# FP4 feed-forward stages: the gated tile's division by its block scales moves to GpSimd, and its rounding one tile later

**Trace summary.** The page is one execution under the profiler, slowest core; times in us unless marked ns, Lnnn a source line. Parts: engine busy times, 40 slices in busy tenths (PEclk is TensorE's granted clock), DMA queues, the critical chain, the costliest instruction groups (busy, mean ns, idle before and its releaser), DMA issues. The chain is left out here.

```text
span 2817.4 us, 42261 instructions
## 1 busy us (share of the span) xinstructions
PE 2208.8 (78%) x11395; PEld 1396.7 (50%) x11396; DVE 1910.2 (68%) x3818; ACT 866.3 (31%) x1671; POOL 831.2 (30%) x831
## 2 busy tenths in 40 slices
PE   1788896668898857888867688888888977488885
PEld 1455665335565655667633233333333356366664
DVE  5799966028899676667965466666666627666687
ACT  1111212001221222333334235445455533233332
POOL 1344431004444356555300200000000014555551
PEclk9999985558999858999989789999999995599998
DMA  4000000200000141222323532232232005222234
GB/s 146 1 0 0 0 1 0 36 9 1 0 0 0 53 159 57 78 78 88 114 63 88 107 45 30 42 47 32 38 46 38 11 1 161 73 78 78 76 113 139
DMA packets 105554, 149.90 MB, mean 53 GB/s; under 512 B 19110, under 2 KB 75724, under 8 KB 104908
## 3 DMA queue, kind: packets, MB, share of 16 engines
q1 hardware_dynamic: 85696, 98.14, 15.2%
q0 software_dynamic: 17472, 48.80, 5.4%
q10 hardware_dynamic: 2252, 1.29, 0.2%
HBM read 100.71 MB, written 47.20 MB: 53 GB/s over the span
## 5 line engine op out<-in xcount | busy, mean ns | idle before, releaser
L1742 DVE TENSOR_REDUCE t_nm<-ps 128x1 f32<-128x512 f32 (+3 forms) x768 | 396.7, 553 | 179.0 <-PE ps L1824 114.3
L1804 ACT ACTIVATE t_E<-ps 128x1024 f32<-128x1024 f32 (+3 forms) x384 | 305.8, 810 | 290.2 <-PE ps L1848 193.0
L1311 PE MATMUL ps<-m_w,m_xT 128*128 (+1 forms) x1248 | 348.1, 414 | 1.1 <-issue 1.1
L1821 PE MATMUL ps<-t_Ks,t_Qs 96*128 96x512 bf16 (+3 forms) x768 | 250.3, 352 | 80.9 <-DVE t_nm L1742 39.2
L567 PE MATMUL ps<-wdT,f_hT 128*128 128x256 f32 (+1 forms) x768 | 218.7, 433 | 61.7 <-DVE X L472 59.7
L1311 PEld LDWEIGHTS ps<-m_w,m_xT 128*128 128x128 f32 x1248 | 223.0, 190 | 56.4 <-issue 5.9
L1821 PEld LDWEIGHTS ps<-t_Ks,t_Qs 96*128 96x128 bf16 x768 | 73.4, 99 | 314.4 <-DVE t_nm L1742 266.4
L567 PEld LDWEIGHTS ps<-wdT,f_hT 128*128 128x128 f32 (+1 forms) x768 | 156.8, 214 | 120.2 <-issue 89.8
L1845 PE MATMUL ps<-t_Qs,t_Ks 98*128 98x512 bf16 (+3 forms) x768 | 207.7, 337 | 6.7 <-DMA t_Qs<-t_mT 5.1
L1331 PE MATMUL ps<-m_w,m_hT 128*128 (+1 forms) x1248 | 202.5, 298 | 0.3 <-DVE m_hT L1410 0.3
L494 POOL TENSOR_TENSOR f_h<-f_h,f_hmagic 128x704 f32<-128x704 f32 x64 | 109.4, 1710 | 297.4 <-DVE f_h L182 297.4
(11 more groups left out here) (272 smaller groups left out, 4076.6 us busy)
## 6 DMA issues: line engine op xcount, KB each, us to landing
m_yl<-m_picked_out SPq DMA_DIRECT2D x64, 256.0 KB, 2.8
m_raw<-in_L_ffn_rw SPq DMA_DIRECT2D x48, 256.0 KB, 3.2
t_parts<-t_qkv_part SPq DMA_DIRECT2D x64, 192.0 KB, 2.8
t_Qs<-t_parts SPq DMA_DIRECT2D x96, 128.0 KB, 4.3
t_Ks<-t_parts SPq DMA_DIRECT2D x96, 128.0 KB, 6.8
m_rows<-m_xn SPq DMA_DIRECT2D x16, 512.0 KB, 4.2
m_xg<-m_rows POOLq DMA_DIRECT2D x64, 128.0 KB
X<-in_L_attn_x SPq DMA_DIRECT2D x4, 1024.0 KB, 14.2
```

Source lines behind the costliest of these rows:

```text
L1311: last = nc.tensor.matmul(ps[:, H1 + u, :], xT[:, u, kx, k, :], of_expert(w1, kw, e, k), start=n == 0, stop=n == 3 * DC - 1)
L1742: nc.vector.tensor_reduce(dst, ps[:, MAXB + k % 2, 0:n], AX_X, ALU.max, negate=True).then_inc(max_ok, 1)
L1804: nc.scalar.activation(E[:, s % NPB, :, 0:n], ps[:, bank:bank + 2, 0:n], ACT.Exp, scale=float(HD) ** -0.5).then_inc(e_ok, 1)
L1821: last = nc.tensor.matmul(o[:, 0:n], Qs[0:STACK, c, h, qb * P:(qb + 1) * P], Ks[0:STACK, c, h, k0:k0 + n], start=True, stop=not diag)
```

**Old kernel.**

| what | before |
|---|---|
| time, median of 3 (lowest, highest) | 2822.08 us (2821.21, 2822.6) |
| the profiled execution, its span | 2819.43 us, 2817.4 us |
| VectorE busy in 140 to 340 us, five windows of 40 us | 36.95, 36.84, 36.88, 36.81, 36.87 us |
| TensorE busy in the same windows | 35.12, 35.49, 35.46, 35.63, 35.50 us |
| GpSimd busy in the same windows | 16.95, 17.49, 17.49, 17.49, 17.48 us |
| granted TensorE clock in each of them | 0.96 |
| VectorE, one gated tile: gate product, block maximum, scale, reciprocal | 0.88, 0.89, 0.21, 0.43 us |
| VectorE, its two mask operations (L177, L180) and the add (L182) | 0.53, 0.53, 0.89 us |

**Reference program.**

```python
def fp4_quant_dequant(x):                      # blocks of 16 along the last axis
    xb = x.reshape(shape[:-1] + (shape[-1] // BLOCK, BLOCK))
    scale = jnp.max(jnp.abs(xb), axis=-1, keepdims=True) / 6.0
    scale = jnp.maximum(scale, jnp.float32(1e-12))
    xn = xb / scale
    idx = jnp.searchsorted(_MID, jnp.abs(xn))
    q = _GRID[idx] * jnp.sign(xn) * scale
    return q.reshape(shape)
...
gate = fp4_linear(x, w_gate)
y = fp4_linear(x, w_up)
h = jax.nn.silu(gate) * y
return fp4_linear(h, w_down)
...
x = x + 0.5 * _L0_ffn_ref(_layernorm(x, axis=-1), L0_ffn_w_gate, L0_ffn_w_up, L0_ffn_w_down)
x = x + _L0_attn_ref(_layernorm(x, axis=-1), L0_attn_W, L0_attn_b)
x = x + 0.5 * _L0_ffn_ref(_layernorm(x, axis=-1), L0_ffn_w_gate, L0_ffn_w_up, L0_ffn_w_down)
```

**Modification.** fp4_scale for h now also multiplies the reciprocal by TIE, a factor just under one that fp4_divide had applied. GpSimd multiplies h by that reciprocal (h_divide), and VectorE rounds it (round_h) in the following step. The waits and the order in a step follow: VectorE does round_h(n+1), then make_h(n+2); GpSimd does h_finish(n+1), then h_divide(n+2). TensorE and ScalarE are as before.

```diff
@@ -391,6 +391,7 @@
         x_turned, x_stored = sem("x_turned"), sem("x_stored")
         gate_ok, up_ok, silu_ok, h_ok, h_round, h_quant = map(
             sem, ("gate", "up", "silu", "h", "h_round", "h_quant"))
+        h_scaled, h_div = map(sem, ("h_scaled", "h_div"))
         h_turned, h_stored, down_ok, x_added = map(sem, ("h_turned", "h_stored", "down", "x_added"))
         xn_flat = xn[:, :, :].rearrange("p t d -> p (t d)")
         block = ctx.enter_context(nc.Block())
@@ -439,12 +440,13 @@
                                         ps[:, UP:UP + 2, 0:FH], ALU.mult).then_inc(h_ok, 1)
                 nc.vector.drain()
                 s = hs[:, buf, :, :]
-                fp4_scale(nc, h[:, buf, :], HB, s[:, 0, :], s[:, 1, :], s[:, 2, :], tie=False)
-                nc.vector.drain()
+                fp4_scale(nc, h[:, buf, :], HB, s[:, 0, :], s[:, 1, :], s[:, 2, :]).then_inc(h_scaled, 1)
+
+            def round_h(n, buf, first_two=False):
+
+                dve.wait_ge(h_div, n + 1)
                 if not first_two:
                     dve.wait_ge(h_quant, n - 1)
-                fp4_divide(nc, h[:, buf, :], HB, s[:, 2, :])
-                nc.vector.drain()
                 fp4_round_up(nc, h[:, buf, :], hmagic[:, buf % 2, :]).then_inc(h_round, 1)
 
             if first:
@@ -454,9 +456,10 @@
             x_rounding(0)
             dve.sem_inc(h_turned, 1)
             x_stats(1)
-            make_h(0, 0, True)
+            make_h(0, 0)
             x_normalise(1, 2)
-            make_h(1, 1, True)
+            round_h(0, 0, True)
+            make_h(1, 1)
 
             def step(n, g, s, end):
                 j = s % GT
@@ -464,6 +467,8 @@
                     x_rounding(g + 1)
                 if j == 2 and has(g, 2):
                     x_stats(g + 2)
+                if exists(n, 1):
+                    round_h(n + 1, (s + 1) % 4, isinstance(n, int) and n == 0)
                 if exists(n, 2):
                     make_h(n + 2, (s + 2) % 4)
                 if j == 2 and has(g, 2):
@@ -495,13 +500,18 @@
                 nc.gpsimd.drain()
                 fp4_times(nc.gpsimd, h[:, buf, :], HB, hs[:, buf, 1, :]).then_inc(h_quant, 1)
 
+            def h_divide(n, buf):
+                pool.wait_ge(h_scaled, n + 1)
+                fp4_times(nc.gpsimd, h[:, buf, :], HB, hs[:, buf, 2, :]).then_inc(h_div, 1)
+
             rstd(0)
             x_divide(0)
             x_rescale(0)
             rstd(1)
+            h_divide(0, 0)
+            x_divide(1)
             h_finish(0, 0)
-            x_divide(1)
-            h_finish(1, 1)
+            h_divide(1, 1)
 
             def step(n, g, s, end):
                 j = s % GT
@@ -509,8 +519,10 @@
                     x_rescale(g + 1)
                 if j == 2 and has(g, 2):
                     rstd(g + 2)
+                if exists(n, 1):
+                    h_finish(n + 1, (s + 1) % 4)
                 if exists(n, 2):
-                    h_finish(n + 2, (s + 2) % 4)
+                    h_divide(n + 2, (s + 2) % 4)
                 if j == 2 and has(g, 2):
                     x_divide(g + 2)
             turns(pool, step)
```

**Effect.** Change in run time: +0.83%.

| | before | after |
|---|---|---|
| median of 10 runs each (lowest, highest) | 2818.59 us (2805.38, 2822.6) | 2842.73 us (2830.38, 2852.94) |
| the profiled execution, its span | 2819.43 us, 2817.4 us | 2830.38 us, 2828.2 us |
| ratio after to before, 95% interval | | 1.0083 (1.0062 to 1.0105) |
| first to last silu of the first FP4 stage | 310.37 us | 322.99 us |
| the same of the second | 313.29 us | 323.27 us |

The two stages lost 12.6 and 10.0 us. Some 14 steady groups of 1.76 us each give 24.6 us, and the medians stand 24.1 us apart. The two profiled executions are only 10.8 us apart in span, since the stages between and behind the FP4 ones ran faster in the one of after (227.8 us from the last silu of the first FP4 stage to the first of the second, against 233.2 before); the medians and the groups are what to compare.

What follows compares the result with a forecast made beforehand. The prediction took VectorE, with hardly any slack, to bound the steady FP4 loop; walking one group through its durations gave 4 us more, over some 14 groups +56 us: 2878 us, range 2825 to 2905 us.

Steps and rivals of the forecast that it cites:

- What bounds the stage before: Steady FP4 loop: VectorE works some 92% of the stage; TensorE's 4.51 us idle ends with VectorE's late residual add.
- The mask operations blocked by the x divide and the x rescale: VectorE's rounding of h: first mask operation lands on GpSimd's x divide (+1.7 us), next round's second on x rescale (+1.8).
- The scales of the next tile run into the finish: VectorE's scales of the next tile meet GpSimd's 1.7 + 1.4 us finish, about +1.3 us each, two or three of four tiles.
- The normalisation and the x rounding lose about 3 us of blocking: On VectorE, the normalisation and the x rounding shed about 3 us of the blocking they had before the change.
- the prediction's walk: Following one steady group of four tiles through the predicted durations: about 44.9 us instead of 40.9, 4 us more.
- The finish ends about 5 us after TensorE wants the tile: At the step with x_rounding, rounding one step later makes the finish about 5 us late for TensorE; before, ready long before.
- The rival: Fast operations mostly slip between GpSimd's, finish never last: 3 us off each of 14 groups, 42 us, 2780 us; faster: chance 0.17.

**Why the prediction was right in direction and wrong in size.**

The main cause of the loss: the change puts VectorE's rounding of h right behind two points at which it has just handed the next group's x to GpSimd. In two of four tiles a mask operation (one of the two short operations that begin the rounding) then has to sit out a 1.93 us GpSimd product and takes 2.09 us instead of 0.53, and TensorE waits at the end of both chains. With the two x products cut to 16 of 1024 columns (the rest of x neither divided nor multiplied back) a group of four tiles took 39.6 us instead of 42.67 and the kernel 2786.7 us instead of 2842.7; the same cut in the kernel before moved it by 7.9 us only and left its group at 40.8 us. The hand-overs of a finish one step later cost less than the wait they replaced: with the cut, TensorE waited 3.8 us per group for the finish, where it had waited 4.5 us for the residual add.

- **Forecast slower, 2878 us (2825 to 2905), measured 2842.7 us.** The direction was right and the time lies in the range, but the loss is 24 us where 56 were forecast: 1.76 us per group instead of 4.0, over the same 14 groups. The steps that failed are the two mis-sized terms below: VectorE's scales beside GpSimd's finish, and the late finish in the step with the x rounding.
- **What bounds the stage before** (VectorE, by way of a 4.5 us wait of TensorE for the residual add behind the normalisation): right. That wait fell to 0.18 us, and in the kernel with the cut x products, where nothing replaced it in full, the change gained 19 to 22 us.
- **The mask operations blocked by the x divide and the x rescale, +1.7 and +1.8 us**: right in place, 1.57 us each measured. Shrinking the two products took 3.1 us off each group.
- **The scales of the next tile run into the finish, +1.3 us each in two or three of four tiles**: this is a term that was mis-sized. The scale operation (L152) was taken to wait for the end of the whole finish. It took 0.19 us: it started 0.04 us before the second of the finish's two products, behind the end of the first. Only the tie multiply behind it was blocked, 0.71 us instead of 0.19, in two of the four tiles: 1.04 us per group where 2.6 to 3.9 were put. That the scale operation came up just in this gap is luck of the timing.
- **The normalisation and the x rounding lose about 3 us of blocking**: right, and slightly more. The mean of a normalising operation fell from 1.08 to 0.70 us (1.5 us per group), the second operation of the x rounding from 1.72 to 0.69, the first from 2.05 to 1.76, and the 0.97 us on the variance's add went as well, which the prediction had left out of this sum. The terms that the prediction names for VectorE (2.5 us of work gone, 3.5 and 2.6 to 3.9 us of blocking gained, 3 us lost) come to 0.6 to 1.9 us more per group; measured, VectorE was busy 2.8 us less, 34.9 instead of 37.7 us. So the loss is not VectorE's amount of work but the waits on chains across the engines, and how the prediction's walk got from its terms to 4 us it does not say.
- **The finish ends about 5 us after TensorE wants the tile, in the step with the x rounding**: the second mis-sized term. TensorE waits there 1.1 or 2.2 us, and 3.7 us one tile earlier, 4.9 or 6.0 us in two places in exchange for the 4.5 us before. TensorE runs slow behind the earlier wait: a gate product took 4.67 us in one group and 4.05 in the next, instead of 2.53 (the mean granted clock was 0.91 in the 40 us around the one and 0.96 around the other). Where it took longer the later wait was the shorter: the steps came as 15.3 and 9.5 us in one group and as 14.2 and 10.6 us in the next, 24.8 us both times. So VectorE and GpSimd set this part of the group, and TensorE's clock cost nothing in it. That holds for the changed kernel. With the rounding late and the division still on VectorE, ten of fourteen groups took 42.1 to 42.2 us, and the four of 43.5 us and more have a gate product of 4.2 us behind the second wait: there the slower TensorE does show in the group.
- **The rival, a gain of 42 us where the fast operations slip in between GpSimd's and the finish is never last**: its size was too high and its condition was not met, but its sign is that of the kernel with the cut x products, 2786.7 us. What kept it from coming true is where the rounding stands.
- **Which half of the change does it.** Late rounding with the division still on VectorE took 2832.2 us and had a blocked mask operation of 1.9 and one of 2.3 us in each group and a wait of 3.6 us. The division on GpSimd with the rounding at once took 2854.3 us, as VectorE waits 1.5 us for each product. Each half is slower than the kernel before (ratios 1.0069 and 1.0143), and together (1.0083) they are less slow than the second alone. Against late rounding alone the whole change is not clearly slower, as the intervals overlap.

The Trainium skill, SBUF — State Buffer, section "Who interferes with whom", says that VectorE and GpSimd share one pair of SBUF ports as an exclusive lock, held for a whole instruction, which tensor_scalar in its faster modes needs and tensor_reduce never does. The trace agrees: tensor_scalar operations of 0.53 us took up to 2.10 us beside GpSimd, and the block maximum took 0.89 us beside GpSimd's finish as it does alone.

The 7.9 us that the cut gained in the kernel before are not a gain of its groups: 7.1 us of them stand ahead of the first silu of the two stages, where VectorE waited 2.04 us for the first x product and 0.33 us with the cut. Still open is whether the order can be had without the blocking. With the x products moved behind GpSimd's finish the mask operations were back at 0.53 us, but new waits of up to 2.9 us came up and the kernel took 2823.6 us, 1.0033 of the kernel before.

**What to carry to other kernels.**

Before work moves from VectorE to GpSimd, mark in the timeline what GpSimd will be doing while VectorE is in its short tensor_scalar operations: here VectorE had 2.8 us less to do per group, and the group became 1.8 us longer, because operations of 0.53 us took 2.09 us in two of four tiles on the way to what TensorE waited for. A delay by a tile did not hide the hand-over here, as the other engine was at work on something else when the delayed step came up. To put the delayed step behind reductions or PSUM work, and not right behind the hand-over of something else, is what this suggests; no run tried it. And when a chain of two engines sets a stage, look at the gap between two of an engine's instructions as well as at their length: an operation of 0.19 us that started in it was not held up.

**What the runs showed that was not expected.**

- VectorE's scalar_tensor_tensor with both tensors in SBUF is held up too: beside GpSimd's product it took 1.42 to 1.51 us instead of 0.89 in the run with late rounding alone. In the kernel before it never met GpSimd (0.89 us in every instance from 100 to 300 us, at most 0.894). The Trainium skill, GPSIMD Engine Reference, section "Key points", names two SBUF inputs beside the faster modes as what contends, and the 1.42 us agree with it.
- The engine that starts first keeps its time and the other waits, also when GpSimd is the later one: its x rescale took 2.15 us instead of 1.93 when a mask operation had begun 0.16 us ahead of it.
- Single executions say little of 1%: the changed kernel ran from 2830.38 to 2852.94 us and the kernel before from 2805.38 to 2822.6 us, while the changed kernel's steady group is 42.67 us in nearly every instance of its trace.
